# Four graph layers on one core: when a block's dense step opens behind its edge sums, and what is issued early around it

**Trace summary.** One profiled execution on the slowest core, in us unless ns is written; L12 is line 12 of the kernel. 1 busy time (PEld: TensorE's weight loads), 2 busy tenths in 40 slices (PEclk: granted clock), 3 DMA queues, 4 the chain that ended last, 5 costly groups with the idle time before them and its releaser, 6 DMA issues.

```text
span 6079.6 us, 91946 instructions
## 1 busy us (share of the span) xinstructions
PE 4406.5 (72%) x24058; PEld 3403.4 (56%) x24058; DVE 2734.5 (45%) x8975; ACT 1130.0 (19%) x2117; POOL 4091.2 (67%) x3645
## 2 busy tenths in 40 slices
PE   2457777766666663999998988888878888744444
PEld 1445555544444442898886766666656666533333
DVE  7977777677777776332224542222212222122222
ACT  2622222222222222111112331111110000000000
POOL 3247777588888885763434547777757777677777
PEclk7567767766666766999999997888876666655555
DMA  5623333365555665664446774444444444322222
GB/s 155 215 82 94 94 92 93 85 100 97 101 100 98 101 100 115 213 189 134 125 126 200 259 253 138 158 152 159 153 125 131 129 131 128 103 58 59 58 59 57
DMA packets 569201, 763.24 MB, mean 126 GB/s; under 512 B 87577, under 2 KB 468016, under 8 KB 558176
## 3 DMA queue, kind: packets, MB, share of 16 engines
q0 software_dynamic: 190256, 287.00, 22.0%
q1 hardware_dynamic: 327452, 421.40, 21.8%
q10 hardware_dynamic: 51334, 52.94, 2.6%
HBM read 525.52 MB, written 235.79 MB: 125 GB/s over the span
## 4 chain that ended last, share of the span: by engine, by line
PE 32%; POOL 21%; DMA 20%; issue 17%; DVE 7%; ACT 1%; DVEq 1%; POOLq 0%; ACTq 0%; SPq 0%
POOL ring L922 17%; PE PS L2451 11%; DMA part<-ring,cur 11%; PE PS L2326 7%; PE PS L2363 4%; DMA ring<-tab_l3c,SRC 3%; POOL part L944 3%; DMA ring<-tab_l3a,SRC 2%; PE PS L2588 2%; PE PS L2292 2%; DMA ring<-tab_l3b,SRC 2%; DVE ACC_B L1717 1%; PE PS L2353 1%; PE PS L2528 1%; PE PS L2530 1%
## 5 line engine op out<-in xcount | busy, mean ns | idle before, releaser
L2326 PE MATMUL PS<-QSEL,ring 128*128 128x64 f32 x7436 | 1437.7, 345 | 754.9 <-DMA ring<-tab_l3c,SRC 333.8
L2326 PEld LDWEIGHTS PS<-QSEL,ring 128*128 128x128 f32 x7436 | 1345.1, 257 | 1025.3 <-issue 504.5
L944 POOL DMA_INDIRECT part<-ring,cur x625 | 1005.5, 1609 | 239.9 <-issue 154.8
L922 POOL DMA_INDIRECT ring<-tab_l3b,SRC x625 | 598.9, 958 | 231.0 <-issue 219.7
L922 POOL DMA_INDIRECT ring<-tab_l3a,SRC x625 | 602.3, 964 | 214.7 <-issue 198.9
L922 POOL DMA_INDIRECT ring<-tab_l3c,SRC x625 | 595.9, 953 | 217.0 <-issue 192.6
L922 POOL DMA_INDIRECT ring<-tab_l,SRC x593 | 581.7, 981 | 234.8 <-issue 172.5
L2292 PE MATMUL PS<-ACC_B 128*128 128x320 f16 x2568 | 589.7, 394 | 90.1 <-DVE ACC_B L1717 87.8
L1751 DVE TENSOR_TENSOR ACC_B<-ACC_B,PS 128x128 f32 (+1 forms) x314 | 80.1, 255 | 1142.5 <-PE PS L2326 1142.5
L2388 PE MATMUL PS<-SCR,SEL 128*32 128x128 f32 x1250 | 282.2, 409 | 409.5 <-DVE SCR L1791 400.5
L2363 PE MATMUL PS<-XM,SCR 128*128 128x512 f32 x960 | 570.2, 727 | 0.0
(11 more groups left out here) (492 smaller groups left out, 6828.8 us busy)
## 6 DMA issues: line engine op xcount, KB each, us to landing
ring<-pairs_d SPq DMA_DIRECT2D x60, 1280.0 KB, 6.3
pairs_d<-ACC_B ACTq DMA_DIRECT2D x320, 160.0 KB
SCR<-pairs_d SPq DMA_DIRECT2D x40, 1280.0 KB, 6.1
tab_l3a<-SCR SPq DMA_DIRECT2D x40, 1024.0 KB, 4.4
tab_l3b<-SCR SPq DMA_DIRECT2D x40, 1024.0 KB
SCR<-in_src SPq DMA_DIRECT2D x125, 320.0 KB, 3.8
ACC_A<-pairs_d SPq DMA_DIRECT2D x20, 1280.0 KB, 6.8
tab_l3c<-SCR SPq DMA_DIRECT2D x40, 512.0 KB
```

Of the source, the lines that this page charges most:

```text
L922: pool.indirect_dma_start(ring[:, slot, 0:width], None, tab[p][:, :], bass.IndirectOffsetOnAxis(SRC[:, t:t + 1], 0)).then_inc(sem(f"pair_i ...
L944: pool.indirect_dma_start(part_d[m][:, :], bass.IndirectOffsetOnAxis(cur[:, s:s + 1], 0), ring[:, s, 0:D], None, compute_op=ALU.add).then_ ...
L2326: ins = mm(PS[:, s, ch * QWIN:(ch + 1) * QWIN], rows, hot, start=e == 0 and ch == 0, stop=e == end, skip_group_check=True)
```

**Timings so far.**

| | us |
|---|---|
| median of three runs | 6083.19 |
| the three runs | 6083.19, 6092.28, 6081.81 |
| the profiled execution | 6081.4 |
| its span on the core | 6079.6 |
| p0, last gather issued | 1135.92 |
| p1, first scatter to last | 1180.81 to 2380.81 |
| first gather of p6 | 4468.70 |
| first gather of p7 | 5284.46 |

**Computes.**

```
h = relu(layernorm(x)); x = x + GAT(h)       # softmax over each node's incoming edges, weighted sum of rows of h @ W
h = relu(layernorm(x)); x = x + GCN(h)       # sum over edges of (h @ weight)[src] * edge_weight
h = relu(layernorm(x)); x = x + SAGE(h)      # three convolutions: mean of neighbours @ W_l + h @ W_r, hidden width 256
h = relu(layernorm(x)); x = x + RGCN(h)      # three convolutions with 8 relations: mean per (node, relation) @ W[r], + root
```

**Change tried.** A. **Slack.** SLACK = 4: part j of block b's dense step moves from turn b + 2, tile j, to turn b + 1, tile j + 4 (parts 12 to 15 go to the first four tiles of turn b + 2). So `turn` gets two blocks, `last` and `first`; the waits `added` ask for one quad more; `remaining` holds block 37 from part 12 on, 38 and 39. Turns 0 and 1 are written out for every engine, and turn 1 has block 0's first parts. `TILEF`'s check asks for the new slack.

B. **Lead.** In p0 the ring is used as 32 slots of half width (`gathered`), and the four tiles of a quad share one semaphore, on which TensorE waits at the quad's first tile.

C. **Early sources.** SP loads the first three halves of source numbers before p0 (and again behind the last half of p1, for a further round), instead of at p1's start; the hots of p0 that lay in that memory (`QHOT`) move. VectorE's wait for `tab_l` before p1 goes.

D. **Degrees.** PE's 40 products move from between p0 and p1 to behind the unit sums; VectorE's use of them to behind the statistics of parts group 1.

E. **Root.** In ACT's program the square root moves from part 8 to part 6 of the dense step.

F. **Count pairs.** The first two loads of pairs are issued behind the parts of groups 1 and 2, and the wait for span stores behind group 0's; the stores of x of groups 8 and 9 go behind the first units.

```
+FIRST_SLOTS = 2 * SLOTS
+SLACK = 4
...
-        QHOT = SCR[:, 0:512].bitcast(BF16).rearrange("p (s e w) -> p s e w", s=4, e=QUAD)
+        QHOT = SCR[:, 3200:3712].bitcast(BF16).rearrange("p (s e w) -> p s e w", s=4, e=QUAD)
...
-        def turns(eng, turn, apart=False):
-
-            if apart:
-                for i in range(LAG):
-                    turn(i, None, 0, 0)
-            else:
-                with eng.Fori(0, LAG) as i:
-                    turn(i, None, 0, 0)
+        def turns(eng, turn):
+
+            turn(0, None, None, 0, 0)
+            turn(1, None, (0, 0, 0), 0, 0)
             pairs = (TURNS - LAG) // 2
             with eng.Fori(0, pairs) as r:
-                for u in range(2):
-                    turn(2 * r + u + LAG, 2 * r + u, u, r)
+                turn(2 * r + LAG, (2 * r, 0, r), (2 * r + 1, 1, r), 0, r)
+                turn(2 * r + LAG + 1, (2 * r + 1, 1, r), (2 * r + 2, 0, r + 1), 1, r)
...
+        def dense_step(dense, j, k, last, first, added):
+
+            if j < SLACK and last is not None:
+                dense(TURN - SLACK + j, k, *last, added)
+            if j >= SLACK and first is not None:
+                dense(j - SLACK, k, *first, added)
 
         def remaining(step):
 
             for b in range(TURNS - LAG, BLOCKS):
-                for j in range(TURN):
+                for j in range(TURN - SLACK if b == TURNS - LAG else 0, TURN):
                     step(j, b, b % 2, b // 2)
...
+        def gathered(p, slot):
+
+            return ring_flat[:, slot * D:(slot + 1) * D] if p == 0 else ring[:, slot, 0:PASS[p]["F"]]
...
             sp.wait_ge(sem("x_kept"), 16)
-            sp.wait_ge(sem("handed"), HANDED["wgt_made"])
+            def load_sources(q, h):
+                src = a["src"][bass.ds(q * HALF * P, HALF * P)].rearrange("(o e) -> o e", o=1).to_broadcast([P, HALF * P])
+                sp.dma_start(src_bc[:, h, :], src).then_inc(sem(f"src_bc{h}"), 16)
+            sp.wait_ge(sem("handed"), HANDED["spans_counted"])
+            for q in range(3):
+                load_sources(q, q)
...
-            sp.wait_ge(sem("handed"), HANDED["src_col"])
...
                     if sources_used is not None:
                         sp.wait_ge(sem("spot_ready"), sources_used)
                         sp.sem_inc(sem("turn"), 1)
-                    src = a["src"][bass.ds(q * HALF * P, HALF * P)].rearrange("(o e) -> o e", o=1).to_broadcast([P, HALF * P])
-                    sp.dma_start(src_bc[:, h, :], src).then_inc(sem(f"src_bc{h}"), 16)
+                        load_sources(q, h)
...
                 sp.wait_ge(sem("spot_ready"), (k + 1) * HALVES)
                 sp.sem_inc(sem("turn"), 1)
+                for q in range(3):
+                    load_sources(q, q)
+            for h in range(3):
+                sp.wait_ge(sem(f"src_bc{h}"), km * (16 * THIRD_USES[h]) + 16)
+                sp.sem_inc(sem("turn"), 1)
...
             for g in range(GROUPS):
                 parts(g)
+                if g == 0:
+                    for v in range(3):
+                        sp.wait_ge(sem(f"span_stored{v}"), km * (16 * stores[v]) + 16)
+                        sp.sem_inc(sem("turn"), 1)
+                if 1 <= g <= 2:
+                    load_pairs(g - 1)
                 if g >= 2:
                     keep_x(g - 2)
...
-            for b in range(2):
-                load_pairs(b)
-            for g in range(GROUPS - 2, GROUPS):
-                keep_x(g)
...
             load_units(0)
+            for g in range(GROUPS - 2, GROUPS):
+                keep_x(g)
+            sp.wait_ge(sem("x2_kept"), 16 * GROUPS)
...
-            pool.iota(TILEF.rearrange("o (g e) -> o g e", e=TURN), [[P, TP // TURN], [0, TURN]], base=-P * (LAG - 1), channel_multiplier=0,
+            pool.memset(TILEF[:, 0:SLACK], 0.0).then_inc(sem("x_padded"), 1)
+            pool.iota(TILEF[:, SLACK:SLACK + TP - TURN].rearrange("o (g e) -> o g e", e=TURN), [[P, TP // TURN - 1], [0, TURN]], base=0, channel_multiplier=0,
...
-                width = PASS[p]["F"]
+                slots, per = (FIRST_SLOTS, QUAD) if p == 0 else (SLOTS, 2)
...
-                        if t == ahead or t % QUAD == 0 and t >= ahead + SLOTS:
-                            filled = (t - SLOTS) // QUAD + 1 if t > ahead else 0
+                        if t == ahead or t % QUAD == 0 and t >= ahead + slots:
+                            filled = (t - slots) // QUAD + 1 if t > ahead else 0
...
-                                        bass.IndirectOffsetOnAxis(SRC[:, t:t + 1], 0)).then_inc(sem(f"pair_in{slot // 2}"), 16)
+                                        bass.IndirectOffsetOnAxis(SRC[:, t:t + 1], 0)).then_inc(sem(f"pair_in{slot // per}"), 16)
...
-                            added = act.snap(kq + TURN // QUAD * i + CREDIT)
+                        added = act.snap(kq + TURN // QUAD * i + (CREDIT + SLACK // QUAD))
...
-            def norm_block(n, u):
+            def norm_root(n):
 
                 act.wait_ge(sem("norm_step"), n * 5 + 3)
                 nc.scalar.activation(std[:, 0:1], std[:, 0:1], ACT.Sqrt).then_inc(sem("std_made"), 1)
+
+            def norm_block(n, u):
+
...
             def l1_dense(j, k, b, u, r, added):
+                if j == 6:
+                    norm_root(nth_block(act, km, k, b, 0))
                 if j == 8:
                     norm_block(nth_block(act, km, k, b, 0), u)
...
                 rounds_reset("p1")
-                for u in range(2):
-                    dve.wait_ge(sem(f"tab_out{u}"), km * (8 * BLOCKS) + 16)
-                    dve.sem_inc(sem("turn"), 1)
...
-            dve.wait_ge(sem("turned"), TURNED["degrees_tr"])
-            link(vec.tensor_scalar(per_degree[:, :], PS[:, 4, 0:BLOCKS], 1.0, None, ALU.max))
-            link(vec.reciprocal(per_degree[:, :], per_degree[:, :]))
+            def degrees():
...
                 rows_stats(g)
+                if g == 1:
+                    degrees()
...
-                        if e % 2 == 0 and ahead is None:
-                            pe.wait_ge(sem(f"pair_in{slot // 2}"), landed)
+                        if e % (QUAD if p == 0 else 2) == 0 and ahead is None:
+                            pe.wait_ge(sem(f"pair_in{slot // (QUAD if p == 0 else 2)}"), landed)
...
             sums(0, l1_dense)
-            pe.wait_ge(sem("handed"), HANDED["degrees_made"])
-            for b in range(BLOCKS):
-                ins = mm(PS[:, 4, b:b + 1], MULTI[0:1, b * P:(b + 1) * P], ones[0:1, 0:1], start=True, stop=True)
-            ins.then_inc(sem("turned"), 1)
...
                 span_sums(0).then_inc(sem("span_mm"), 1)
 
+            pe.wait_ge(sem("handed"), HANDED["degrees_made"])
+            for b in range(BLOCKS):
+                ins = mm(PS[:, 4, b:b + 1], MULTI[0:1, b * P:(b + 1) * P], ones[0:1, 0:1], start=True, stop=True)
+            ins.then_inc(sem("turned"), 1)
```

More of the change, by code:

```diff
@@ L475, in scattered_by, with first_landings @@
             return (n - m + PARTS - 1) // PARTS
+        def gathered(p, slot):
+            return ring_flat[:, slot * D:(slot + 1) * D] if p == 0 else ring[:, slot, 0:PASS[p]["F"]]
+        def first_landings(quad):
+            return sum(t % FIRST_SLOTS // QUAD == quad for t in range(LAG * TURN, T))
         def five(q):
@@ L1751, in quad, with turn @@
                         vec.tensor_tensor(v, v, PS[:, s, 0:C * QWIN].rearrange("p (c w) -> p c w", w=QWIN), ALU.add).then_inc(sem("psum_free"), 1)
-                    def turn(i, b, u, r):
-                        added = dve.snap(kq + TURN // QUAD * i + (CREDIT + 1))
+                    def turn(i, last, first, u, r):
+                        added = dve.snap(kq + TURN // QUAD * i + (CREDIT + SLACK // QUAD))
                         if p == 0:
@@ L1764, in turn @@
                             quad(4 * i + g, g, bases[g])
-                            if b is not None:
-                                for j in range(4 * g, 4 * g + 4):
-                                    dense(j, k, b, u, r, added)
+                            for j in range(4 * g, 4 * g + 4):
+                                dense_step(dense, j, k, last, first, added)
                     for g in range(AHEAD):
@@ L2330, in tile, with turn @@
                             ins.then_inc(sem("mm_done"), 1)
-                    def turn(i, b, u, r):
-                        added = pe.snap(kq + TURN // QUAD * i + CREDIT)
+                    def turn(i, last, first, u, r):
+                        added = pe.snap(kq + TURN // QUAD * i + (CREDIT + SLACK // QUAD))
                         for j in range(TURN):
-                            tile(4 * i + j // QUAD, j // QUAD, j % QUAD, j, None if p == 0 and b is None else landed(j, i if p else b), QUAD - 1,
-                                 TURN * i + j if p == 0 and b is None else None)
-                            if b is not None:
-                                dense(j, k, b, u, r, added)
```

(12 more changed lines are left out.)

36 lines of the change are left out of this document (17 added, 19 removed).

**Predicted.** GpSimd's gathers were taken to pace the first pass, its scatters the next, the chain itself the stretches between. Terms summed to -48.6 us from 6081.4, giving 6032.8, plus 1.8 for the median: 6034.6, say 6035; range 6018 to 6060.

**Outcome.** Faster: a run takes 0.82% less time than it did.

The changed kernel took 6035.28 us (median of four runs, 6030.9 to 6037.6), the kernel before 6085.88 on the same chip (four runs, 6081.81 to 6092.28): a ratio of 0.9918, 95% interval 0.9902 to 0.9933, some 50 us less. The forecast was 6035, range 6018 to 6060. Span of the profiled execution, the fastest of the four: 6029.2 us, against 6079.6.

A forecast was written before the change was run, and what follows sets the result against it.

The forecast's parts named there:

- Lead: First pass: the long wait moves from tile 48 to 64, gathers run 20.5 us earlier; with the root, -17.5 us.
- 3 us deducted: First pass: 1 us for block 0's dense step in turn 1, 2 us for TensorE waiting for a quad's four landings.
- The followers' pace: First pass: VectorE and TensorE hold 19.87 us a turn, need 19.6, and reach 19.0 with the root's early step.
- First pass to scatters: Last add to first scatter: one block fewer, degrees moved away, window load late next; -17.9 us, ends -14 and -20.
- Scatter pass: 625 scatters stay paced by GpSimd, repeated source loads lie beside the last scatters; 0, or 3.0 us if uncovered.
- Pairs: Parts and count pairs before the first unit product: early loads delay the groups about 7.2 us; +1.8 us net.
- the price at -4: Good end of the count pairs' term: pairs run beside the parts without delaying them, -4 us instead of +1.8.
- Tails: Behind the second and third gather passes one block fewer follows the last add; -7.8 and -5.2 us.
- End: Kernel's end: block 37 is out earlier, so VectorE's 2.13 us wait for the last old x shrinks; -2.0 us.
- (B): Rival: stall only put off, first pass gains 0 to 2 us, pairs cost 6; 6056 us, chance 0.10.
- (C): Rival: the followers' turn in the first pass grows over 21.0 us; at 22.0 the time is 6119 us; chance 0.06.
- (D): Rival: four tiles too few, the data checks run every loop twice; over 10000 us, chance 0.01.

The follow-up runs named there:

- slack_16_root_at_8: Changed kernel with the slack back at 16 tiles and the square root back at part 8; median 6059.29 us, -20.3 us to the kernel before.
- keep_sooner: Changed kernel with each store of x issued one group sooner, on two semaphores in turn; 6022.54 us against 6033.78 for the changed kernel.
- root_at_8: Changed kernel with the square root back at part 8 of the dense step; -46.6 us to the kernel before, ratio 0.9907 to 0.9940.

**Why the prediction was right, and where not.**

- **Lead.** Right in place: tile 64 waits, the gathers end 20.4 us earlier (at 1115.55, just ahead of the 1116 to 1120 forecast), the last add 19.2. That 20.4 meets 16 x 1.284 = 20.5 is partly luck: the two short waits behind the long one (3.19 and 2.83 us) went too, and the gathers then went at 1.293 us each instead of 1.284, which over 560 of them costs 5.0 us. Of the 3 us deducted 1.2 came: the last add ends 5.8 us behind the last gather, 4.7 before.
- **The followers' pace.** This step is not borne out, though its term came out. The 19.87 us a turn that the followers "hold today" and the 19.6 that they would need made the root a condition of the gain. In the profile with the old steps and the wider ring they held 19.0 and kept up. Nor is 19.87 fixed: in the second profile of the kernel before they went at 20.4 a turn, 12 to 15 us behind the gathers all through the pass. What the root is worth in the median execution stays open (above).
- **First pass to scatters.** Right within 0.1 us, and the degrees' part is confirmed by undoing it (12.8 us). What is late next was named as the window load; it is that and VectorE's opening with ScalarE's copy at once. The products over the windows began 4.3 us behind the first window load's issue (1135.36); the prediction's 2.4 and 2, the latter an estimate, give 4.4.
- **Scatter pass.** The 0 was wrong. +7.6 was measured, of which 2.0 are the wait at tile 614 beside the repeated source loads, which the prediction named and took to be covered, and 1.6 the first five scatters; the other 4.0 can't be told from the pass's own variation.
- **Pairs.** Right in sign and mechanism: the fourth group was 7.4 us late for 7.2. The size was 1.7 short, in small pieces: the last group was issued 8.0 us later behind the last scatter (2407.67 there, 2429.11 before), not 7.2, the way from there to the last split gave back 0.7 of the 1.4 us that I took off for a contention that would end, and the last products and casts took 3.4 for 3.2. The rule of the Trainium skill that was weighed here (page "DMA: Bandwidth & Descriptors", section "Queues, rings and completion order": descriptors on an engine are consumed in ring order) stands: the 11.8 us landing of the store behind the pairs agrees with it, and the price at -4 has fallen.
- **Tails.** Right in kind, too small by 2.4 and 2.3 us: I took off a block of the steady kind (9.0 and 5.1), and what went was the first block of the tail, which cost 10.7 (4433.48 to 4444.20 on ScalarE) and 7.5 (5262.61 to 5270.09). In both, TensorE's granted clock was lower in the first block than in the next (last section).
- **End.** -2.2 for -2.0: the wait for the last old x is gone.
- **The sum.** That -50.4 meets -48.6 so closely is partly luck: the scatter pass and the pairs came out 9.3 us worse than forecast, the two tails 4.7 and the first pass 1.7 better, and four stretches that were taken at 0 changed by -4.6 together, which no step of the prediction explains.

The other rivals: that the lead gives nothing (B) and that the kernel gets slower (C) fell with the first timeline; no loop ran twice (D).

**What to carry to other kernels.**

Where an engine issues at its own pace behind one long stall, buy distance at the stall: the gain here was about the number of added slots times the pace, 20.4 us for 16 slots, and the followers caught up within the pass. A load put ahead of a chain of loads, adds and stores on the same queue holds up the later steps of the chain, here by 7.4 to 8.0 us; look first at the order within the chain, where the stores that stood right behind fresh loads cost 9.1 us. A transfer called covered is worth a look at what it lies beside: three repeated loads held up one scatter in every profile. Before a gain is put down to an edit, undo that edit alone: the table reloads seemed to be the root's doing, and went with the slack.

**What the runs showed that was not expected.**

**TensorE's clock in the tail.** Windows (span; busy PE, PEld, DVE, ACT, POOL; PEclk; DMA share; GB/s) of the first block behind the second gather pass, in the kernel before and in slack_16_root_at_8:

```profile
4433.50:4444.20 10.70, 9.72 (x24) 4.44 (x24) 0.00 (x0) 3.27 (x8) 0.00 (x0) 0.84 0.13 53
...
4405.25:4414.25 9.00, 8.03 (x24) 3.85 (x24) 0.00 (x0) 3.27 (x7) 0.00 (x0) 1.00 0.16 65
```

The same 24 matmuls took 9.72 us of TensorE at 0.84 and 8.03 at 1.00. The blocks behind the third gather pass, in the kernel before:

```profile
5262.60:5270.00 7.40, 6.50 (x12) 3.08 (x12) 0.00 (x0) 1.76 (x4) 0.00 (x0) 0.64 0.00 0
...
5270.00:5275.20 5.20, 4.15 (x12) 1.88 (x12) 0.00 (x0) 1.92 (x5) 0.00 (x0) 1.00 0.25 102
```

in the changed kernel:

```profile
5220.00:5224.00 4.00, 1.97 (x18) 1.83 (x17) 1.33 (x4) 0.57 (x2) 0.00 (x0) 1.00 0.36 146
...
5224.00:5229.40 5.40, 4.15 (x12) 1.88 (x12) 0.00 (x0) 2.12 (x5) 0.00 (x0) 1.00 0.00 2
```

and in keep_sooner:

```profile
5207.00:5215.40 8.40, 7.18 (x12) 3.25 (x12) 0.00 (x0) 2.08 (x5) 0.00 (x0) 0.62 0.00 1
...
5215.40:5220.00 4.60, 4.15 (x12) 1.88 (x12) 2.70 (x9) 1.31 (x4) 0.00 (x0) 1.00 0.28 114
```

Here the 12 matmuls of the first block took 6.50 us of TensorE at a mean granted clock of 0.64, between the levels of 1.2 and 2.4 GHz, and 4.15 at 1.00. In the changed kernel TensorE has 18 matmuls at 1.00 right in front of it (the window from 5220 to 5224); in the kernel before, the 6.6 us in front had 20 matmuls at 0.62, and the block began at the lower level. But the level in front doesn't decide it: in keep_sooner the 4 us in front show 0.95, and the block 0.62 and 7.18 us again. So this stretch took 14.4 us in some profiles with the change and up to 17.4 in others (two blocks each). What decides it there the runs don't show.

**The table loads.** In the loop before, a load stood ahead of a span cast in each pass of the loop and another ahead of the root, 38 in all; with a root in front of the loop it is 2. The Trainium skill, page "ScalarE: Activation LUTs", section "Table sets: the hidden batching unit", says that cheap functions such as copy and relu are in every set; the trace agrees as far as these go, for casts, copies and relus ran without a reload between them and the root. So the load ahead of the cast was not there for what the cast needs.

**Followers in step.** In the second profile of the kernel before GpSimd did not wait over 0.3 us for the ring after 414 us, nor TensorE for a gather from 480 to 700, and yet the followers stayed 12 to 15 us behind for all the pass. The mean granted clock from 440 to 580 us was 0.71 there, 0.80 in the changed kernel, which caught up at that time. But root_at_8 caught up too, at 18.55 us a turn (quads 15 to 47), with 0.70. So the clock alone does not explain it; what does stays open.
